# Differences of the last two iterates on VectorE, and three value products made early, in a stack of four cross-attention layers

## The edit

All four differences are made by VectorE, in the last sweep, one unit behind the scans. Both change products of a sequence use the same two PSUM banks, so that the two others are free for three of the four direct value products of the first half, `AHEAD`. These are made between the second and the third change product, copied by ScalarE to `VX` (sweep buffers), and added to `X` by VectorE between the two groups of heads. The output projection leaves these three out. ScalarE makes the last two Abs before the last two Sigmoids, and the scores of the first sequence wait for three Abs, not four.

```diff
-            for q in range(2 * B - 1):
-                pool.wait_ge(*after("h", 8 * (SWEEPS_BF + SWEEPS_F + 1) + DC * (q + 1)))
-                now, then = (a[:, :, q % B, q // B, 1:T + 1] for a in (H, H4))
-                nc.gpsimd.tensor_tensor(DH[q], now, then, ALU.subtract).then_inc(sem("dd"), 1)
...
+        AHEAD = ((0, 0), (0, 1), (1, 0))
+        VX = [AAB[b] for b in range(B)]
...
             def moved(q):
 
-                pe.wait_ge(*after("dd", q + 1) if q < 2 * B - 1 else after("dl", 1))
+                pe.wait_ge(*after("dd", q + 1))
+                if q >= B:
+                    pe.wait_ge(*after("ad", q % B + 1))
...
-                        last = mm(bank(q % B, 2 - 2 * (q // B) + mo), WGB[:, c, mo * P:(mo + 1) * P], DH[q][:, c, :], c == 0, c == DC - 1)
+                        last = mm(bank(q % B, 2 + mo), WGB[:, c, mo * P:(mo + 1) * P], DH[q][:, c, :], c == 0, c == DC - 1)
...
+            def direct(b, mo):
+
+                pe.wait_ge(*after("att_q", CHUNKS["a0"] + 2 * b + mo + 1))
+                for c in range(DC):
+                    last = mm(bank(b, mo), feat(w("Wv", 2), c, mo), XN[:, c, b, tj(0)], c == 0, c == DC - 1)
+                last.then_inc(sem("vx_mm"), 1)
...
             moved(0)
             moved(1)
-            pe.wait_ge(*after("att_q", CHUNKS["a0"] + 2 * B))
+            pe.wait_ge(*after("wv", 2))
+            for b, mo in AHEAD:
+                direct(b, mo)
             moved(2)
             moved(3)
             pe.wait_ge(*after("kv_kb", KEYS["a0"] + 2))
-            pe.wait_ge(*after("ad", 2 * B))
-            maxima_pe(pe, "a0", 0, qs=QS0, second=counted)
+            pe.wait_ge(*after("att_q", CHUNKS["a0"] + 2 * B))
+            pe.wait_ge(*after("vx", len(AHEAD)))
+            pe.wait_ge(*after("ad", 2 * B - 1))
+
+            def tested(b):
+                if b:
+                    pe.wait_ge(*after("ad", 2 * B))
+
+            maxima_pe(pe, "a0", 0, qs=QS0, second=counted, freed=tested)
...
+                        ahead = j == 0 and (b, mo) in AHEAD
                         for c in range(DC):
-                            mm(bank(b, mo), feat(w("Awo", 2), c, mo), ST[b][:, c, :], c == 0, False)
-                        for c in range(DC):
+                            last = mm(bank(b, mo), feat(w("Awo", 2), c, mo), ST[b][:, c, :], c == 0, ahead and c == DC - 1)
+                        for c in range(DC) if not ahead else ():
                             last = mm(bank(b, mo), feat(w("Wv", 2), c, mo), XN[:, c, b, tj(j)], False, c == DC - 1)
...
-            for q in range(2 * B):
+            for q in BS:
                 moved(q)
+                tested(q)
+            for n, (b, mo) in enumerate(AHEAD):
+                act.wait_ge(*after("vx_mm", n + 1))
+                act.wait_ge(*after("h", 8 * (SWEEPS_BF + SWEEPS_F + 1) + 6 + 2 * b))
+                nc.scalar.activation(VX[b][:, mo, :], bank(b, mo), ACT.Copy).then_inc(sem("vx"), 1)
+            for q in range(B, 2 * B):
+                moved(q)
+            for q in range(B, 2 * B):
+                tested(q)
...
+            def difference(q):
+
+                dve.wait_ge(*after("h", 8 * (SWEEPS_BF + SWEEPS_F + 1) + DC * (q + 1)))
+                now, then = (a[:, :, q % B, q // B, 1:T + 1] for a in (H, H4))
+                TT(DH[q], now, then, ALU.subtract).then_inc(sem("dd"), 1)
...
+                        if last and q >= 2:
+                            difference(q - 2)
...
-            sweep(SWEEPS_BF + SWEEPS_F, H)
-            q = 2 * B - 1
-            dve.wait_ge(*after("h", 8 * (SWEEPS_BF + SWEEPS_F + 2)))
-            TT(DH[q], H[:, :, q % B, q // B, 1:T + 1], H4[:, :, q % B, q // B, 1:T + 1], ALU.subtract).then_inc(sem("dl"), 1)
+            sweep(SWEEPS_BF + SWEEPS_F, H, last=True)
+            difference(2 * B - 1)
...
-            attn_dve(dve, "a0", 0, begun=True)
+            def ahead_added(*at):
+                if at in ((), (0, 1)):
+                    for n, (b, mo) in enumerate(AHEAD):
+                        dve.wait_ge(*after("vx", n + 1))
+                        xd = X[:, mo, b, tj(0)]
+                        ins = TT(xd, xd, VX[b][:, mo, :], ALU.add)
+                    ch.link(ins)
+
+            attn_dve(dve, "a0", 0, begun=True, then=ahead_added)
```

More of the change, by code:

```diff
@@ L135, in xattn_stack_kernel @@
             (("okc", 4), ("dtx1", 8)),
-            (("dd", 3), ("dm0", 8)),
+            (("dd", 4), ("dm0", 8)),
             (("xr", B * J), ("dtr", 1), ("dm1", 8)),
@@ L574, in nunit, with maxima_pe @@
             return LAYER[p] * B * J + n2(j, b)
-        def maxima_pe(pe, p, j, masked=False, qs=QS, second=None):
+        def maxima_pe(pe, p, j, masked=False, qs=QS, second=None, freed=None):
             sets = key_sets(p)
@@ L579, in maxima_pe @@
                 for b in BS:
+                    if freed and i == 0:
+                        freed(b)
                     if i == 0:
@@ L755, in _ @@
             sp.dma_start(MKU[:, :], mask.broadcast_to([P, -(-M // 4)])).then_inc(sem("ld_mask"), 16)
-            sp.wait_ge(*after("dd", 2 * B - 1))
-            sp.wait_ge(*after("dl", 1))
+            sp.wait_ge(*after("dd", 2 * B))
             sp.dma_start(WA[:, z_:sizes[0]], m0[:, z_:sizes[0]]).then_inc(sem("ld_ffn"), 16)
@@ L1081, in mlp @@
                                 last.then_inc(sem("f2_mm"), 1)
-            pe.wait_ge(*after("wv", 2))
             attention0(0)
@@ L1619, in _, with tested @@
                 gates(j + SWEEPS_BF)
+            CHANGE = (UGB[0], GZB[0], UGB[1], GZB[1])
             def moved(q):
                 act.wait_ge(*after("dh_mm", q + 1))
[L1623 to L1626, removed]
+                at = 4 * (q % B) + 2
+                act.wait_ge(*after("h", 8 * (SWEEPS_BF + SWEEPS_F + 1) + (8 if q >= B else 6)))
+                nc.scalar.activation(CHANGE[q], ps[:, at:at + 2, :], ACT.Abs).then_inc(sem("ad"), 1)
+            def tested(q):
                 act.wait_ge(*after("ad", q + 1))
-                nc.scalar.activation(change, change, ACT.Sigmoid, bias=cn("steep"), scale=-STEEP / (4.0 * TOL),
+                nc.scalar.activation(CHANGE[q], CHANGE[q], ACT.Sigmoid, bias=cn("steep"), scale=-STEEP / (4.0 * TOL),
                                      accum_out=OKC[:, q:q + 1]).then_inc(sem("okc"), 1)
@@ L2026, in memory, with sweep @@
                 TS(NF[:, :, 0:4], ps[0:M, 2, T - 16:T].rearrange("p (b n) -> p b n", b=B)[:, :, 0:4], D ** 0.5, None, ALU.mult).then_inc(sem("nf"), 1)
-            def sweep(j, dst, gate=lambda q: UGB[q % B], opg=OPG, z=Z, aa=AAB, gz=GZB, between=None):
+            def difference(q):
+                dve.wait_ge(*after("h", 8 * (SWEEPS_BF + SWEEPS_F + 1) + DC * (q + 1)))
+                now, then = (a[:, :, q % B, q // B, 1:T + 1] for a in (H, H4))
+                TT(DH[q], now, then, ALU.subtract).then_inc(sem("dd"), 1)
+            def sweep(j, dst, gate=lambda q: UGB[q % B], opg=OPG, z=Z, aa=AAB, gz=GZB, between=None, last=False):
                 for q in range(2 * B + 1):
```

## The program it belongs to

```python
x_norm = _rms(x, norm1_scale)
q, v, z = x_norm @ Wq + bq, x_norm @ Wv + bv, x_norm @ Wz + bz
def step(h_prev, zt_gt):                       # scanned over 1024 steps
    z_t, g_t = zt_gt
    gate = jax.nn.sigmoid(z_t @ Wgz + bgz + h_prev @ Wgh + bgh)
    h_t = (1.0 - gate) * h_prev + gate * z_t + g_t * h_prev
    return (h_t, h_t)
...
qh = (q @ Awq + abq).reshape(B, S, H, hd)      # 8 heads over 77 keys
...
mem_out = jnp.einsum('bhsm,bmhd->bshd', probs, vh).reshape(B, S, D) @ Awo + abo
combined = h_seq + mem_out + v * 0.1
x_res = x + combined
x_norm2 = _rms(x_res, norm2_scale)
return x_res + jax.nn.gelu(x_norm2 @ Wf1 + bf1) @ Wf2 + bf2
```

## Where the time went without the edit

| | |
|---|---|
| time, median of 3 runs | 927.39 us (922.25 to 929.02) |
| profiled execution, and its span | 923.17 us, 921.4 us |
| busy: TensorE, VectorE, ScalarE, GpSimd | 842.5, 518.2, 448.6, 59.5 us |
| chain that ended last, by engine | PE 62%, DVE 19%, ACT 14% |
| fourth difference, on VectorE (L2060) | at 177.99, 1.22 us |
| Abs and Sigmoid of one unit's change on ScalarE (L1626, L1628) | 1.02 and 1.15 us; the fourth Abs at 181.20 |
| scores of the first half on the chain | 182.32 to 194.18; a set starts every 2.9 us |
| scores of the second half | 239.4 to 246; a set starts every 1.6 us |
| first attention scores of the first half, TensorE | 198.07, 3.61 us for 16 |
| TensorE on the chain from the output projection on | at 215.64, 30.32 us |
| VectorE idle between the two groups of heads of the first half | before 214.89, 5.53 us |

### One profiled run, no edit

The page is one execution under the profiler, slowest core; times in us unless marked ns, Lnnn a source line. Parts: engine busy times, 40 slices in busy tenths (PEclk is TensorE's granted clock), DMA queues, the critical chain, the costliest instruction groups (busy, mean ns, idle before and its releaser), DMA issues.

```text
span 921.4 us, 10232 instructions
## 1 busy us (share of the span) xinstructions
PE 842.5 (91%) x4232; PEld 386.4 (42%) x4232; DVE 518.2 (56%) x708; ACT 448.6 (49%) x659; POOL 59.5 (6%) x44
## 2 busy tenths in 40 slices
PE   6988999699999999987899998999888989888987
PEld 2535444253434444553224334234455434544342
DVE  3479999733422012165735226369869595994442
ACT  3785222523345225344352543658865468752624
POOL 1000001320000000002100000000012000210000
PEclk9999999769999999997899999999989999999999
DMA  7000000100100000030000000000000000000011
GB/s 287 1 1 1 0 0 1 66 26 1 47 1 1 0 1 0 1 136 1 1 1 1 1 1 2 1 1 0 1 1 1 1 0 1 1 1 1 1 46 46
DMA packets 3005, 15.60 MB, mean 17 GB/s; under 512 B 657, under 2 KB 913, under 8 KB 2321
## 3 DMA queue, kind: packets, MB, share of 16 engines
q1 hardware_dynamic: 2816, 12.88, 3.6%
q0 software_dynamic: 144, 2.10, 0.5%
HBM read 12.87 MB, written 2.10 MB: 16 GB/s over the span
## 4 chain that ended last, share of the span: by engine, by line
PE 62%; DVE 19%; ACT 14%; issue 2%; DMA 2%; SPq 0%; POOL 0%; DVEq 0%; ACTq 0%
PE ps L419 60%; ACT AR L649 3%; DVE VB L665 3%; DVE AR L2045 3%; DVE AR L2042 3%; DVE AR L2041 2%; DMA WA<-in_m 2%; ACT AR L1893 2%; ACT AR L1883 1%; DVE AR L2192 1%; DVE VB L2045 1%; DVE WA L2045 1%; ACT AR L1590 1%; DVE AR L681 1%; ACT AR L1859 1%
## 5 line engine op out<-in xcount | busy, mean ns | idle before, releaser
L419 PE MATMUL ps<-AR,WA 128*128 128x512 f32 (+2 forms) x716 | 307.6, 594 | 6.9 <-DVE AR L2425 3.6
L419 PEld LDWEIGHTS ps<-AR,WA 128*128 128x128 f32 (+2 forms) x716 | 130.5, 188 | 172.5 <-issue 158.0
L419 PE MATMUL ps<-AR,CN 128*128 128x512 f32 (+3 forms) x304 | 103.5, 602 | 4.7 <-DVE AR L512 1.9
L419 PE MATMUL ps<-AR 128*64 128x128 f32 (+5 forms) x680 | 99.6, 416 | 8.5 <-ACT AR L1893 2.0
L681 DVE TENSOR_TENSOR AR<-ps,AR 128x512 f32<-128x512 f32 x24 | 16.6, 691 | 102.8 <-ACT AR L654 102.8
L419 PEld LDWEIGHTS ps<-AR 128*64 128x64 f32 (+4 forms) x680 | 52.4, 164 | 47.4 <-issue 22.0
L649 ACT ACTIVATE AR<-ps 77x2048 f32<-77x2048 f32 x24 | 43.9, 1868 | 43.9 <-PE ps L419 32.7
L665 DVE TENSOR_REDUCE VB<-ps 128x16 f32<-128x1232 f32 x32 | 44.9, 1438 | 35.8 <-PE ps L419 35.1
L419 PEld LDWEIGHTS ps<-AR,CN 128*128 128x128 f32 (+2 forms) x304 | 35.4, 158 | 51.7 <-issue 34.4
L1607 ACT ACTIVATE AR<-ps 128x512 f32<-128x512 f32 (+1 forms) x40 | 23.8, 596 | 62.6 <-DVE AR L2045 38.3
L419 PE MATMUL ps<-KB,WA 128*128 128x512 f32 (+1 forms) x120 | 53.1, 610 | 0.9 <-ACT AR L1876 0.9
(11 more groups left out here) (333 smaller groups left out, 1140.1 us busy)
## 6 DMA issues: line engine op xcount, KB each, us to landing
WA<-in_m SPq DMA_DIRECT2D x1, 2856.0 KB, 9.4
WA<-in_m SPq DMA_DIRECT2D x1, 2560.0 KB, 15.6
X<-in_xT POOLq DMA_DIRECT2D x1, 2048.0 KB, 9.3
WA<-in_m SPq DMA_DIRECT2D x1, 2048.0 KB, 7.2
out<-X SPq DMA_DIRECT2D x4, 512.0 KB, 3.1
WB<-in_m SPq DMA_DIRECT2D x1, 1024.0 KB, 4.7
AR<-in_rows SPq DMA_DIRECT2D x1, 640.0 KB, 10.0
WA<-in_m SPq DMA_DIRECT2D x1, 512.0 KB, 16.4
```

The lines of the kernel that those rows point to most:

```text
L419: return nc.tensor.matmul(out, lhsT, rhs, start=first, stop=last)
```

## Forecast, written ahead of the run

VectorE's chain of the last sweep was taken to set the end, then ScalarE's evictions, then TensorE. Earlier scores 4.7, clock 6.7 and projection 5.2 sum to 16.6 us, from 927.4 to about 911 us, range 905 to 918.

## On the chip

New time over old: 0.9834, so faster.

| | before | after |
|---|---|---|
| time, median (range) | 927.62 us (922.25 to 929.02, 4 runs) | 911.17 us (909.03 to 911.81, 4 runs) |
| profiled execution, and its span | 923.17 us, 921.4 us | 911.81 us, 909.6 us |
| the stretch (see below) | 88.79 us | 72.12 us |
| start of the scores, from the start of the stretch | 25.13 us | 20.59 us |
| chain by engine: PE, DVE, ACT | 62, 19, 14% | 72, 10, 15% |

The ratio is 0.9834 (95% interval 0.981 to 0.9859). It became 16.67 us shorter in the two profiled executions; the difference of the medians is 16.4 us.

The account below looks back on a forecast made before the run.

Parts of the forecast that it names:

- the fall came in the wait that is now filled, so I expect 1.00: First half's scores: granted clock 1.00 instead of 0.50, since TensorE's 5.39 us wait before the third change product is filled.
- The size of the clock: First half's scores, faster transposes and first attention scores: a clock of 1.00 instead of 0.50 is worth about 6.7 us.
- The 0.9 us that the forecast took off: Scores: about 0.9 us lost again, since the count behind the second set must wait for the last test.
- the fourth difference would end 2.7 us earlier: VectorE, last sweep: three GpSimd delays of about 6.3 us go, three differences of 1.22 us each come.
- The start of the scores: First half's scores: start after the third Abs, not the fourth, at about 177.6 instead of 182.3 us, 4.7 us gained.
- the additions: VectorE: the three additions fall into its idle 5.5 us.
- ScalarE kept up: ScalarE, last sweep: it was to keep up with its tests and three copies.
- The output projection: Output projection, where TensorE is the chain: six products leave it, 5.2 us gained.

## Afterwards

### Why the prediction was right, and which step of it was not

The forecast, 911 us with 16.6 us gained, met 911.17 us. Its sum was right and the reason given for one term was incomplete.

**Main cause.** After the last sweep TensorE multiplies each unit's last difference with the gate's weights (four change products) and then makes the attention scores of the first half. Before, it waited three times on this way: 5.39 us ahead of the third change product, 1.56 us ahead of the fourth and 1.16 us ahead of the scores. The clock fell in the first of these waits. Here are the two later waits, and the fall in the busy times by the microsecond:

```profile
179.27 1.89 PE L419 MATMUL ps<-KB 128*128 128x512 bf16 x4 [1.56 <-DVE KB L2060]
...
182.32 1.02 PE L419 MATMUL ps<-CN 128*128 128x204 f32 x2 [1.16 <-issue]
...
173.00:174.00 1.00, 0.00 (x0) 0.00 (x0) 0.96 (x2) 1.00 (x3) 1.00 (x1) 1.00 0.00 0
174.00:175.00 1.00, 0.00 (x0) 0.00 (x0) 1.00 (x1) 0.97 (x2) 1.00 (x1) 0.52 0.00 0
```

The change closes two of the waits and leaves 0.45 us of the third, and TensorE's granted clock stays at the upper of its two levels: 1.00 (2.4 GHz) in the scores, where it was 0.50 (1.2 GHz). Together with scores that begin 4.5 us earlier and six products that leave the output projection, this shortens the stretch from the last sweep to the second half's maxima from 88.79 to 72.12 us, by 16.67 us in the traces, close to the difference of the medians (16.4 us). In the table waits, clock and stretch are those of the one traced execution of each kernel, and the time is the median.

| kernel | wait ahead of the third, the fourth change product | clock in the scores | stretch | time |
|---|---|---|---|---|
| before | 5.39, 1.56 us | 0.50 | 88.79 us | 927.62 us |
| before, first wait filled | 0.15, 2.48 us | 0.50 | 89.16 us | 926.8 us |
| before, all waits filled | none, 0.23 us | 1.00 | 82.54 us | 920.54 us |
| changed, GpSimd's differences back | 0.16, 2.48 us | 0.50 | 83.21 us | 917.43 us |
| changed, fourth difference late | none, 3.02 us | 0.50 | 82.15 us | 919.76 us |
| changed, no early products | 4.71 us, none | 0.50 up to 0.4 us into them, then 1.00 | 79.80 us | 916.27 us |
| changed, unused products in the wait | none, none | 1.00 | 77.17 us | 914.46 us |
| changed | none, none | 1.00 | 72.12 us | 911.17 us |

**The step that failed: "the fall came in the wait that is now filled, so I expect 1.00".** The clock did fall in that 5.39 us wait, but filling it is not enough. With products of the same shape put into this wait of the kernel before and nothing else, the time was 926.8 us (ratio 1.0002): TensorE then waited 2.48 us ahead of the fourth change product, for the difference that VectorE made late, and the clock fell there. Nor is filling it needed for a clock of 1.00 in the scores: without the early products TensorE idled for 4.71 us there, and the clock, low for about 3 us, was up again 0.4 us into the scores. In the table the clock of the scores goes with the wait ahead of the fourth change product: 0.50 in the four kernels that have 1.56 us or more of it, 1.00 in the four that have none or 0.23 us. (That is one trace of each kernel, and no threshold follows from it.) VectorE's differences close this later wait in the change, so the forecast had the clock right for a reason that it did not give; in that, it was lucky. Two runs show this from both sides. With GpSimd's differences and products that nobody reads in all three waits, the kernel before took 920.54 us with the clock at 1.00, although VectorE was no earlier. And with the fourth difference alone made late in the changed kernel, 3.02 us of waiting and a clock of 0.50 were back in the profiled execution, and the median was 919.76 us.

**The size of the clock.** The prediction put it at 6.7 us. The run with all three waits filled against the one with the first filled gives 6.62 us of the stretch (89.16 to 82.54). What is left of 16.67 us after the 4.54 us of the earlier start and 5.05 us of the projection is 7.1 us. The 0.9 us that the forecast took off, for the count behind the second set of scores, was not lost: on the chain that set's piece ends at 184.47 us, and the count's product began at 184.50.

**VectorE.** That the fourth difference would end 2.7 us earlier was right, and its reason too: it ended 3.0 us earlier, with the multiply at 1.22 us where it took 3.38 us beside GpSimd's subtraction. Before, that subtraction ran from 157.37 to 160.61 us, and the multiply that began at 158.31 us ended at 161.69, 1.08 us behind it. The Trainium skill, SBUF — State Buffer, "Who interferes with whom", says that a VectorE instruction with two SBUF inputs and a GpSimd instruction that reads SBUF exclude each other until the first is done; the trace agrees. What the prediction did not see is that this move is worth more than its 3 us: with GpSimd's differences put back into the changed kernel the stretch was 11.09 us longer in the traced execution (919.71 us), with the clock at 0.50 in the scores. The four executions ran from 912.80 to 921.42 us, and by the medians the move is worth 6.3 us (917.43 against 911.17).

**The start of the scores and the additions.** Forecast 4.7 us earlier, measured 4.54 (25.13 to 20.59 us into the stretch). TensorE's early products, and not the third difference, set the third change product: they ended at about 178.9 us, the difference at about 178.5. ScalarE kept up; TensorE waited 0.45 us for the third Abs. The three additions ran from 201.13 us for 1.89 us, in VectorE's idle time.

**The output projection.** Forecast 5.2 us; TensorE's piece on the chain went from 30.32 to 25.17 us. The run that made the six products in the wait but used none of them, with a clock of 1.00, had a stretch 5.05 us longer than the changed kernel. By the medians it is 3.3 us (914.46 against 911.17), and the intervals of the two ratios overlap, so this term is shown by the traces and not by the times.

**What stays open.** Without the early products TensorE idled for 4.71 us, nearly as long as before, but the clock came back after about 3 us, at the start of the scores, and the time was 916.27 us: by the forecast's terms, with an empty wait as a low clock in all the scores (6.7 us) and six more products in the projection (5.2 us), it would have been about 923. The runs do not settle why it came back there and not in the kernel before, where TensorE waited twice more, 1.56 and 1.16 us, ahead of the scores.

### What to carry to other kernels

Where the granted clock falls, look for all of TensorE's waits up to the next dense work, and not only for the one in which it fell: closing the first moved the fall to the next. Taking work off an engine that hinders the critical one can be worth more than the time that it gives back there, if TensorE waits for what is late: here 3.0 us on VectorE's chain, and 6.3 us by the medians. Work that has to be done anyhow fills a wait best: here unused products kept the clock, and used ones gave another 5 us in the traces (3.3 us by the medians).

### What the runs showed of the hardware

The clock fell in waits of 2.48 and 3.02 us, in the traces with GpSimd's differences and with the late fourth difference. It seems not to fall there in all executions: with the fourth difference late, ten executions of one kernel took 912.96 to 915.81 us (mean clock 0.975 or more) or 918.95 to 921.81 us (0.972 or less), and only one, at 921.05 us, was traced. How soon it rises differs too. In four traces it was low when the same first attention products began: at 198.07 us in the kernel before, 200.12 with the first wait filled, 197.96 with GpSimd's differences put back into the changed kernel, and 199.43 with the fourth difference late. It was back at 1.00 at about 201.3, 204.9, 204.0 and 202.2 us, an estimate from the mean clock of the microsecond in which it rose (0.83, 0.55, 0.52 and 0.91). The Trainium skill, TensorE: Matmul & The Clock Gate, "Part 1: The HAM clock gate", says that the point at which the clock rises differs between runs of one kernel; the four traces agree, as far as the products are the same, though the kernels are not.

Once down, the clock stayed at 0.50 in the kernel before from about 174 to 201 us, through the scores, although TensorE counts as busy for 12.68 of the 13 us from 182 to 195 us, and rose only in the attention's first products, which began at 198.07 us. In the run without early products it was up again at about 180.6 us, behind 3.42 us of change products. Why it rises behind the one and not in the other was not tried.
